# By-key scores start behind 14 row units instead of 16

## What was changed

AHEAD, the number of row units that precede step 0, goes from 16 to 14 on every engine. The last two units (62 and 63) fall in step 24, which had none. The tables that place the maxima count units, so the maxima of group g still follow unit 8g+9 and their second part unit 8g+10; counted in steps both come one step later. What hangs on a step number (turning, projection, normalisation) keeps its step.

```diff
         STEPS = [(grp, kt) for grp in range(NG) for kt in range(NT)]
         UNITS = NG * 8
-        AHEAD = 16
+        AHEAD = 14
         MAXIMA_AFTER = {8 * grp + 9: grp for grp in range(NG)}
         SECOND_AFTER = {8: 0, **{8 * grp + 10: grp for grp in range(1, NG)}}
         TURN_STEPS = {**{4 * grp + 6: grp for grp in range(NG - 2)}, 4 * NG - 3: NG - 2}
```

## What the kernel has to compute

```python
x = _layernorm(x + attn(x))                # linear attention, 16 heads of 64, gated
# cross-attention
qh = split_heads(q @ W_q + b_q)            # 16 heads of 16
kh = split_heads(k @ W_k + b_k)
vh = split_heads(v @ W_v + b_v)
score = jnp.einsum('bhqd,bhkd->bhqk', qh, kh) / jnp.sqrt(jnp.float32(hd))
attn = jax.nn.softmax(score, axis=-1)
out = jnp.einsum('bhqk,bhkd->bhqd', attn, vh)
x = _layernorm(x + out.transpose(0, 2, 1, 3).reshape(B, T, D) @ W_o + b_o)
# spectral block
x = _layernorm(x + real(ifft(fft(x) @ w)) + bias)
```

## The kernel as it stood

| | |
|---|---|
| time, median of 3 runs | 217.99 us (216.67 to 218.36) |
| the profiled execution | 217.47 us |
| its span, slowest core (core 0) | 215.7 us; the cores 211.2 to 215.7 us |
| busy: TensorE, VectorE, ScalarE | 190.9 us (88%), 146.8 us (68%), 109.3 us (51%) |
| chain that ended last | PE 62%, DVE 26%, DMA 4%, ACT 3% |
| row maxima in that chain (line 1058) | 11% |
| first and last row unit on TensorE | 132.1 and 182.3 us |
| first and last by-key score on TensorE | 142.8 and 196.3 us |

### Profiler output for the unedited kernel

The page is one execution under the profiler, slowest core; times in us unless marked ns, Lnnn a source line. Parts: engine busy times, 40 slices in busy tenths (PEclk is TensorE's granted clock), DMA queues, the critical chain, the costliest instruction groups (busy, mean ns, idle before and its releaser), DMA issues.

```text
span 215.7 us, 3792 instructions; the slowest of 8 cores (211.2 to 215.7 us)
## 1 busy us (share of the span) xinstructions
PE 190.9 (88%) x1436; PEld 142.6 (66%) x1436; DVE 146.8 (68%) x358; ACT 109.3 (51%) x222; POOL 27.3 (13%) x28
## 2 busy tenths in 40 slices
PE   0398999999999999999988997989999899999960
PEld 0276978787897969878977985744554444755750
DVE  0406666887876676586788576899887897462383
ACT  3319947445424452342401514657768576585332
POOL 8100391000000750000000000570000000000000
PEclk9999999999999999999999999999999999999997
DMA  5997088000110499106000029022100000000002
GB/s 90 247 111 283 0 295 316 2 3 2 47 53 0 83 122 140 47 3 229 14 5 0 0 54 95 0 72 51 28 1 5 2 0 5 1 3 0 0 0 97
DMA packets 9057, 13.51 MB, mean 63 GB/s; under 512 B 1232, under 2 KB 6032, under 8 KB 9040
## 3 DMA queue, kind: packets, MB, share of 16 engines
q1 hardware_dynamic: 8192, 12.75, 23.7%
q0 software_dynamic: 128, 0.26, 1.8%
q10 hardware_dynamic: 720, 0.26, 1.0%
HBM read 9.57 MB, written 0.52 MB: 47 GB/s over the span
## 4 chain that ended last, share of the span: by engine, by line
PE 62%; DVE 26%; DMA 4%; ACT 3%; issue 3%; DVEq 0%; SPq 0%; ACTq 0%
PE ps_PJ L328 20%; DVE rowmax L1058 11%; PE ps_OA L614 5%; PE ps_S L328 4%; PE ps_S L407 4%; PE ps_T L328 4%; DMA arena<-in_w_vg 3%; PE ps_OA L441 3%; PE ps_OB L441 3%; DVE state L931 3%; PE ps_OB L420 2%; PE ps_T L413 2%; PE ps_OB L438 2%; PE ps_T L603 2%; DVE arena L920 2%
## 5 line engine op out<-in xcount | busy, mean ns | idle before, releaser
L1058 DVE TENSOR_REDUCE rowmax<-ps_S 128x1 f32<-128x512 f32 x43 | 28.1, 684 | 5.4 <-PE ps_S L580 4.2
L865 ACT ACTIVATE arena<-ps_T 128x512 f32<-128x512 f32 x33 | 18.7, 603 | 3.6 <-PE ps_T L603 3.5
L580 PE MATMUL ps_S<-keys_area,arena 96*128 96x512 bf16 x43 | 16.1, 382 | 0.6 <-DVE rowmax L1058 0.2
L735 ACT ACTIVATE arena<-ps_PJ 128x512 f32<-128x512 f32 x16 | 9.7, 606 | 13.3 <-PE ps_PJ L328 13.3
L603 PE MATMUL ps_T<-arena,keys_area 98*128 98x256 bf16 x86 | 15.8, 273 | 0.3 <-ACT arena L865 0.3
L1058 DVE TENSOR_REDUCE rowmax<-ps_PJ 128x1 f32<-128x512 f32 x21 | 14.4, 684 | 2.2 <-PE ps_PJ L580 1.7
L328 PE MATMUL ps_PJ<-ta_hi,wqk_hi 128*128 128x512 f32 x32 | 14.1, 439 | 0.9 <-DVE wqk_lo L915 0.9
L920 DVE SCALAR_TENSOR_TENSOR arena<-arena 128x512 f32<-128x512 f32 x16 | 11.1, 693 | 4.3 <-ACT arena L736 4.1
L614 PE MATMUL ps_OA<-arena,v 128*32 128x256 f32 x176 | 12.9, 386 | 0.0
L328 PE MATMUL ps_PJ<-ta_hi,wqk_lo 128*128 128x512 f32 x32 | 12.6, 394 | 0.0
L328 PE MATMUL ps_PJ<-ta_lo,wqk_hi 128*128 128x512 f32 x32 | 12.6, 392 | 0.0
(11 more groups left out here) (252 smaller groups left out, 511.8 us busy)
## 6 DMA issues: line engine op xcount, KB each, us to landing
keys_area<-arena SPq DMA_DIRECT2D x12, 128.0 KB, 5.8
arena<-arena SPq DMA_DIRECT2D x20, 64.0 KB, 2.5
keys_area<-in_w_vg SPq DMA_DIRECT2D x2, 512.0 KB, 9.7
keys_area<-in_w_qk SPq DMA_DIRECT2D x2, 512.0 KB, 9.0
arena<-in_w_out SPq DMA_DIRECT2D x2, 512.0 KB, 5.0
arena<-in_dft SPq DMA_DIRECT2D x1, 768.0 KB, 6.8
arena<-in_x_turned SPq DMA_DIRECT2D x2, 256.0 KB, 5.5
arena<-in_w_vg SPq DMA_DIRECT2D x2, 256.0 KB, 6.8
```

The source lines that it names most:

```text
L580: pe.matmul(ps[bank][:], qs[0:STACK, h, t * P:(t + 1) * P], ks[0:STACK, h, :], start=True, stop=True).then_inc(full_dve[bank], 1)
L735: act.activation(e_part[:, side, :], ps[PJ[side]][:], ACT.Exp)
L865: act.activation(probs[n % 3][:, 2 * jj:2 * jj + 2, :], ps[bank][:].rearrange("p (h t) -> p h t", h=2), ACT.Exp).then_inc(evacuated[bank], 1)
L1058: dve.tensor_reduce(dst, ps[bank][:], X, ALU.max).then_inc(evacuated[bank], 1)
```

## Timing with the edit

Change in run time: +4.4%.

The kernel became slower: 227.18 us median (226.25 to 228.61) against 217.78 us; the ratio is 1.0445, 95% interval 1.0396 to 1.0494. The prediction had the direction, and with 222.7 us (220.2 to 225.5) about half of the size; the measured time lies above its range.

A forecast was written before the change was run, and what follows sets the result against it. The prediction took the loop's end to decide, with everything behind step 28 on TensorE's path: 218.0 + 0.5 (ramp and loop) + 3.8 (late row) + 0.4 (units in step 24) = 222.7 us, range 220.2 to 225.5.

The forecast's parts named there:

- The late row of the last group: Loop's end: group 7's second row falls behind the normalisation in VectorE's order, moving step 28 by 3.8 us.
- The units in step 24: Step 24: units 62 and 63 delay the projection that the normalisation waits for by some 0.4 us.
- Ramp and loop: Before the loop 0.5 to 1 us gained; groups 2 to 7 each lose a few tenths; roughly plus 0.5 us net.
- The rival, that the loop's waits close up and bring the end forward by 3 us: Loop: VectorE waits close up, normalisation some 3 us earlier, kernel 218.5 us; chance of within 1% 0.10.

## Afterwards

### Why the prediction was right in direction and wrong in size

The main cause of the measured 4.45% is what the shift does at the loop's end, where the work of the attention's output hangs on step numbers while the row units (one head and 128 queries: scores by TensorE, row maximum by VectorE) do not. A row of maxima then falls behind a long normalisation, two row units meet banks that the output's work is using, and TensorE's clock falls to half behind both. With 14 units ahead but the last two units in step 23, so that step 24 and the last group's rows were as before, the kernel took 218.67 us, only 0.5% over the kernel before.

The traces say where the time goes. Each column is the slowest core of one profiled execution, in us. The turning transposes half of the attention's output into two banks; the projection and then the normalisation follow it; step 28 is the first that needs the last group's second row of maxima.

| stretch | before | the change | 16 ahead, only the row late | 14 ahead, row put back | the change, standstill filled | 14 ahead, last two in step 23 |
|---|---|---|---|---|---|---|
| turning's input to turning | 0.06 | 1.34 | 0.06 | 1.34 | 1.34 | 1.34 |
| turning to end of projection | 5.00 | 7.36 | 4.75 | 9.72 | 8.76 | 4.92 |
| end of projection to step 28 | 3.12 | 6.97 | 6.97 | 3.12 | 6.97 | 3.12 |
| step 28 to the last by-key scores | 5.28 | 6.85 | 6.78 | 5.27 | 4.85 | 5.27 |

The change's column lies 1.28 + 2.36 + 3.85 + 1.57 = 9.06 us above the first; ahead of these stretches the change had gained 0.08 us, and the two spans differ by 9.0 us. The 8.76 us with the standstill filled are those of a core that stayed at half clock longer at the first fall (0.50 through 187 to 190 us).

**The late row of the last group: right in mechanism and in size.** The prediction said that the second row of group 7 falls behind the normalisation of the output's first half in VectorE's order, and put the delay of step 28 at 3.8 us. After the change the normalisation ended at 195.8 us, the row followed at once at 196.03 us, and TensorE stood still for 2.83 us. From the end of the projection to step 28 it took 3.85 us more than before, with only this row late as well as in the change. What makes it possible is that VectorE takes its instructions in order: a 0.4 us operation waited 2.9 us for a normalisation of 4.3 us written ahead of it. The Trainium skill, "PSUM — Partial Sum Buffer", section "Engine vs sequencer instructions", says that VectorE's queue is strictly first in, first out; the trace agrees, with the row 0.25 us behind the normalisation though its inputs had been there since 193.1 us.

**The units in step 24: the step that failed.** The prediction gave units 62 and 63 in step 24 a term of 0.4 us, about their issue time. In its place the shift cost 3.6 us by the end of the projection. The ring of three banks is shared with the turning of the attention's output. Shifted by two, unit 61 takes the bank S1 just ahead of the turning into S1: the turning starts 1.3 us later than its input would allow. Unit 62 wants the bank PJ1 just behind the turning into PJ1, and TensorE waits 0.82 us; with it, the stretch from the turning to the end of the projection grew by 0.9 us on the five cores that kept the full clock, and by 2.4 us on the three that lost it, the slowest among them. The trace before had the ring and the step, but the prediction never wrote down which bank each unit would meet.

**The clock: missing from the sum.** No term stood for it. In the change's slowest core the granted clock was 0.50 (1.2 of 2.4 GHz) in 187 to 189 us, behind the two bank waits, and in 197 to 203 us, behind the 2.83 us standstill; a pair of weighings took 1.9 us in place of 1.0. The first fall cost 1.5 us (2.4 against 0.9 us, above) and the second 1.6 us, from step 28 to the last by-key scores: 3.1 of the 9.0 us. Filling the 2.83 us standstill with unused matmuls kept the clock at 1.00 behind it and brought the kernel from 4.45% to 3.46% over, about 2.1 us, though the row was as late as ever. The Trainium skill, "TensorE: Matmul & The Clock Gate", section "Part 1: The HAM clock gate (the "warmup" mystery)", says that a monitor sets TensorE's clock to 1.2 or 2.4 GHz by how busy the engine has been of late. The trace agrees: stretches lie at 0.50 or 1.00, or between them where the level changes inside, and each fall follows waits of TensorE.

**Ramp and loop: both parts right, the net smaller.** The prediction expected a gain of 0.5 to 1 us from the earlier start of the by-key scores, and 0.5 us net loss after the shorter leads of the maxima. Between the two slowest cores the first score came 0.7 us earlier (142.77 and 142.11 us). From there to the input of step 23's turning it took 39.7 us before, on seven of the eight cores (40.0 on the slowest), and 40.5 to 40.8 us after. TensorE's waits for a row to land grew from 0.6 us to 3.3 us. (The 1.03 us that the prediction read for one group before the change is the idle time of the weight load; the matmul behind it waited 0.65 us.) The two nearly cancel: the turning's input was there at 182.64 us in place of 182.72. The 0.5% that stayed with the last two units in step 23 is therefore not the net of ramp and loop. In that kernel's trace the turning's input was there at 182.62 us, and the turning still started 1.3 us behind it, because unit 61 had its bank; no run prices this wait alone.

**The rival, that the loop's waits close up and bring the end forward by 3 us: fell.** Up to the turning's input, ramp and loop together had gained 0.1 us.

**How far the single runs bear this out.** With 16 units ahead and only the last group's row late, the kernel was 2.6% slower (5.6 us), and the trace gives about the same: 3.85 us to step 28 and 1.5 us of half clock behind it. With 14 ahead and this row put back, the kernel was still 2.9% slower (6.0 us): 1.3 us at the turning and 4.7 us from there to the end of the projection, 2.4 us more than the change has there, since its earlier transposes added a wait of 0.78 us and more time at half clock. So neither the 1.6% that putting the row back saved nor the 2.9% that stayed is the price of one part alone. The sum by the traces of the slowest cores is -0.1 (ramp and loop) + 3.6 (the two units and their banks, 1.5 of it half clock) + 3.9 (the late row) + 1.6 (the half clock behind it) = 9.0 us, where the prediction had 0.5 + 0.4 + 3.8 + 0 = 4.7 us.

### What to carry to other kernels

When one of two interleaved counters is shifted, list everything that hangs on the other one and write out the new meetings around each: which bank the neighbouring items take, and what now stands ahead in each engine's order. A bank met at once costs the wait for the engine that frees it (1.18 and 0.82 us here), not the issue time of the moved work (about 0.2 us a unit). Where TensorE newly stands still for a microsecond or more amid dense work, price the work behind it at half clock as well as at full: the time is that of the slowest core, and here three of eight cores fell behind the short waits and all eight behind the long one. When a step is put back to price it, look in the trace for what the putting back itself adds.

### What the runs showed of the hardware that was not expected

- Two waits of 1.18 and 0.82 us, with some 0.8 us of matmuls between them, were enough for the clock to fall to 0.50 on some cores. Cores 4, 5 and 7 fell, and the five others of the same execution did not, with the same two waits to 0.01 us. A single standstill of 2.83 us was followed by 0.50 on all eight cores.
- Twelve unused matmuls (2.76 us) in the 2.83 us standstill made the kernel about 2.1 us faster.
- A second row landed in about 1.9 us in one group, but in 3.2 us in group 4 of the kernel before (computed by 166.33 us, scores released at 169.49 us); the cause was not looked for.
